# PV in halves of 256 queries, two head groups summed in one PSUM bank, and two VectorE reads one pair later

### What is the reference?

```python
# attention: 16 heads of 8 features, softmax over all 512 keys
attn = softmax(einsum('bhnd,bhmd->bhnm', q * SCALE, k))
out = einsum('bhnm,bhmd->bhnd', attn, v) @ w_proj + b_proj
# ffn of layer 0: top 1 of 8 experts, at most N // E positions each, counted over all sequences
logits = x @ Wr + br
mask = one_hot(argmax(softmax(logits)), E)
pos = cumsum(mask, axis=0) * mask          # a position past the capacity is dropped
# ffn of layer 1: gated, inputs and weights rounded to blockwise FP4
h = silu(fp4_linear(x, w_gate)) * fp4_linear(x, w_up)
out = fp4_linear(h, w_down)
```

### What does the change do?

A block's PV is always issued in two halves of 256 queries, 4 and 6 steps after its last pair was exponentiated (PVLAG is 4 and the case of whole blocks is gone; before, a block went whole 2 steps after, wherever scores of another tile were still being computed). Two groups are summed in one bank: within their 32 columns of weights the second group's values stand 8 columns further, and each has its own column of ones, so the bank is transposed, its sums inverted and its values scaled once per two groups. VectorE reads the projection and the logits two steps after TensorE's step, if scores run there. The tables move projection, routing and two of each four expert products by some steps.

```diff
-PVLAG = 2
+PVLAG = 4
+WITH = 2
-ATTENTION = [(at + 16 * g, (kind, g)) for g in range(G) for at, kind in (
-    (15, "negsplit"), (19, "neg"), (44, "o"), (46, "osum"), (48, "oscale"))] + [(98, ("oback",)), (100, ("proj",))]
+ATTENTION = [(at + 16 * g, (kind, g)) for g in range(G) for at, kind in ((15, "negsplit"), (19, "neg"))]
+ATTENTION += [(at + 16 * (WITH * f + WITH - 1), (kind, f)) for f in range(G // WITH) for at, kind in (
+    (48, "o"), (50, "osum"), (52, "oscale"))] + [(102, ("oback",)), (104, ("proj",))]
-ROUTE = [(102, ("stats", 2)), (104, ("ln", 2)), (113, ("xT", 2)), (117, ("logits",)), (119, ("top",)),
-         (121, ("argmax",)), (123, ("tally",))]
-EXPERTS = [(122, ("gate",)), (124, ("maskT",)), (124, ("xg",)), (128, ("xgT",))]
-EXPERTS += [(U * (2 + e // 4) + (6, 26, 43, 57)[e % 4], ("h", e)) for e in range(E)]
+ROUTE = [(108, ("stats", 2)), (110, ("ln", 2)), (119, ("xT", 2)), (123, ("logits",)), (125, ("top",)),
+         (127, ("argmax",)), (129, ("tally",))]
+EXPERTS = [(128, ("gate",)), (130, ("maskT",)), (130, ("xg",)), (134, ("xgT",))]
+EXPERTS += [(U * (2 + e // 4) + (14, 28, 45, 59)[e % 4], ("h", e)) for e in range(E)]
...
 def columns_at(step):
     found = []
     for half in range(2):
         at = tile_at(step, LAG + PVLAG + 2 * half)
         if at and at[1] % HG == HG - 1:
-            whole = tile_at(step - 2 * half, 0) is not None
-            if not (whole and half):
-                found.append((at[0], at[1] // HG, slice(HALF * half, T if whole else HALF * (half + 1))))
+            found.append((at[0], at[1] // HG, slice(HALF * half, HALF * (half + 1))))
     return found
+def vector_reads_at(step):
+    def late(at, piece):
+        return piece[0] in ("proj", "logits") and tile_at(at, 0) is not None
+    return ([(step - 2, piece, unit) for piece, unit in AT_STEP.get(step - 2, []) if late(step - 2, piece)]
+            + [(step, piece, unit) for piece, unit in AT_STEP[step] if not late(step, piece)])
...
-        vx = [sb(f"vx{s}", [P, NT, H, 32]) for s in range(2)]
+        vx_wide = [sb(f"vx{s}", [P, DH * (WITH - 1) + NT * H * SQUARE]) for s in range(2)]
+        vx = [wide[:, DH * (WITH - 1):].rearrange("p (t h j) -> p t h j", t=NT, j=SQUARE) for wide in vx_wide]
...
+        def window(slot, kt, h):
+            at = DH * (WITH - 1) + SQUARE * (H * kt + h) - DH * (h // HG % WITH)
+            return vx_wide[slot][:, at:at + SQUARE]
+        def ones_of(slot):
+            return [vx[slot][:, :, HG * g:HG * (g + 1), at:at + 1]
+                    for g in range(G) for at in [WITH * DH + g % WITH - DH * (g % WITH)]]
...
-                        if kt == 0 and upto("o", unit, g) > 1:
-                            pe.wait_ge(pv_read, upto("o", unit, g) - 1)
+                        if kt == 0 and g % WITH == 0 and upto("o", unit, g // WITH) > 1:
+                            pe.wait_ge(pv_read, upto("o", unit, g // WITH) - 1)
...
                     for hh in range(HG):
-                        last = te.matmul(ps_pv[32 * hh:32 * (hh + 1), cols], vx[unit % 2][:, kt, HG * g + hh, :],
-                                         prob[:, b % P_RING, hh, cols], start=(kt == cols.start == 0),
-                                         stop=(kt == NT - 1 and cols.stop == T))
+                        last = te.matmul(ps_pv[SQUARE * hh:SQUARE * (hh + 1), cols],
+                                         window(unit % 2, kt, HG * g + hh), prob[:, b % P_RING, hh, cols],
+                                         start=(g % WITH == kt == cols.start == 0),
+                                         stop=(g % WITH == WITH - 1 and kt == NT - 1 and cols.stop == T))
...
-                for piece, unit in AT_STEP[step]:
+                for at, piece, unit in vector_reads_at(step):
...
-                        ve.reciprocal(rsum[:], pv_turned[:, :, DH]).then_inc(rsum_ready, 1)
+                        ve.reciprocal(rsum[:], pv_turned[:, :, WITH * DH:WITH * (DH + 1)]).then_inc(rsum_ready, 1)
...
-                        ve.tensor_tensor(o_sb[:, :, DH * g:DH * (g + 1)], pv_turned[:, :, 0:DH], bcast(rsum[:], DH),
-                                         ALU.mult).then_inc(o_scaled, 1)
+                        values = slice(WITH * DH * f, WITH * DH * (f + 1))
+                        ve.tensor_tensor(o_sb[:, :, values].rearrange("p b (n d) -> p b n d", n=WITH),
+                                         pv_turned[:, :, 0:WITH * DH].rearrange("p b (n d) -> p b n d", n=WITH),
+                                         bcast(rsum[:], DH), ALU.mult).then_inc(o_scaled, 1)
...
```

More of the change, by code:

```diff
@@ L64 @@
 ] + [(-33 + 7 * g, ("rows", g)) for g in range(G)]
-ROUTE = [(102, ("stats", 2)), (104, ("ln", 2)), (113, ("xT", 2)), (117, ("logits",)), (119, ("top",)),
-         (121, ("argmax",)), (123, ("tally",))]
-EXPERTS = [(122, ("gate",)), (124, ("maskT",)), (124, ("xg",)), (128, ("xgT",))]
-EXPERTS += [(U * (2 + e // 4) + (6, 26, 43, 57)[e % 4], ("h", e)) for e in range(E)]
-YSTEP = (U * 4 + 6, U * 4 + 43, (LAST - 1) * U + 101, (LAST - 1) * U + 101)
+ROUTE = [(108, ("stats", 2)), (110, ("ln", 2)), (119, ("xT", 2)), (123, ("logits",)), (125, ("top",)),
+         (127, ("argmax",)), (129, ("tally",))]
+EXPERTS = [(128, ("gate",)), (130, ("maskT",)), (130, ("xg",)), (134, ("xgT",))]
+EXPERTS += [(U * (2 + e // 4) + (14, 28, 45, 59)[e % 4], ("h", e)) for e in range(E)]
+YSTEP = (U * 4 + 6, U * 4 + 43, (LAST - 1) * U + 107, (LAST - 1) * U + 107)
 EXPERTS += [(YSTEP[t], ("y", t)) for t in range(NT)]
@@ L88 @@
 ]
-WEIGHTS = [(65, ("wscale",)), (67, ("wval",)), (78, ("wmagic",)), (80, ("wround",)), (103, ("wT", 0)), (118, ("wT", 1)),
-           (122, ("wT", 2))]
+WEIGHTS = [(65, ("wscale",)), (67, ("wval",)), (78, ("wmagic",)), (80, ("wround",)), (109, ("wT", 0)), (124, ("wT", 1)),
+           (128, ("wT", 2))]
 LATER = [(22, ("loads", 0)), (38, ("loads", 1)), (U + 6, ("biases", 0)), (2 * U + 6, ("biases", 1)),
@@ L101 @@
     OWN: [(-57, ("warm", 14, "consts")), (-23, ("warm", 30, "v"))],
-    LAST - 1: [(99, ("warm", 5, "turned")), (112, ("warm", 4, "rstd2")), (114, ("warm", 3, "xn2")),
-               (118, ("warm", 5, "logits"))],
+    LAST - 1: [(99, ("warm", 5, "turned")), (118, ("warm", 4, "rstd2")), (120, ("warm", 3, "xn2")),
+               (124, ("warm", 5, "logits"))],
     LAST: [(-59, ("warm", 7, "count")), (-43, ("warm", 5, "stats1")), (-39, ("warm", 4, "rstd1")),
@@ L311, in two_layers @@
         pv_turned = sb("pv_turned", [P, T // SQUARE, SQUARE])
-        rsum = sb("rsum", [P, T // SQUARE])
+        rsum = sb("rsum", [P, T // SQUARE, WITH])
         o_sb = sb("o_sb", [P, T // SQUARE, SQUARE])
@@ L673, in other_constants @@
                 for n in range(2):
-                    gp.memset(vx[n][:], 0.0)
+                    gp.memset(vx_wide[n][:], 0.0)
                     pool.drain()
-                    gp.memset(vx[n][:, :, :, DH:DH + 1], 1.0).then_inc(rows_fixed, 1)
+                    for ones in ones_of(n):
+                        last = gp.memset(ones, 1.0)
+                    last.then_inc(rows_fixed, 1)
                 gp.memset(upto_here[:], 1.0)
@@ L869, in event @@
                     "consts": (consts_ready, N_FIRST),
-                    "turned": (pv_read, upto("o", unit, G - 1)),
+                    "turned": (pv_read, upto("o", unit, G // WITH - 1)),
                     "v": (qkv_weights_in, 16 * len(qkv_loads)), "xn2": (xn_ready[2], LAST),
@@ L1139, in _ @@
                     if kind == "o":
[L1140 to L1146, removed]
+                        f = piece[1]
+                        dve.wait_ge(block_done, upto("block", unit, NT * WITH * (f + 1) - 1))
+                        if upto("o", unit, f) > 1:
+                            dve.wait_ge(o_scaled, upto("o", unit, f) - 1)
                         ve.transpose(pv_turned[:].rearrange("p b j -> p (b j)"), ps_pv[:]).then_inc(pv_read, 1)
@@ L1150, in _ @@
                         dve.wait_ge(pv_read, upto("o", unit, piece[1]))
-                        ve.reciprocal(rsum[:], pv_turned[:, :, DH]).then_inc(rsum_ready, 1)
+                        ve.reciprocal(rsum[:], pv_turned[:, :, WITH * DH:WITH * (DH + 1)]).then_inc(rsum_ready, 1)
                     if kind == "oscale":
-                        g = piece[1]
-                        dve.wait_ge(rsum_ready, upto("o", unit, g))
-                        ve.tensor_tensor(o_sb[:, :, DH * g:DH * (g + 1)], pv_turned[:, :, 0:DH], bcast(rsum[:], DH),
-                                         ALU.mult).then_inc(o_scaled, 1)
+                        f = piece[1]
+                        dve.wait_ge(rsum_ready, upto("o", unit, f))
+                        values = slice(WITH * DH * f, WITH * DH * (f + 1))
+                        ve.tensor_tensor(o_sb[:, :, values].rearrange("p b (n d) -> p b n d", n=WITH),
+                                         pv_turned[:, :, 0:WITH * DH].rearrange("p b (n d) -> p b n d", n=WITH),
```

(7 more changed lines are left out.)

### Where does the old version spend its time?

How to read it: one execution, slowest core, us unless ns; L and a number is a source line. 1 busy time by engine, 2 the same in 40 slices (tenths; PEclk the granted TensorE clock), 3 DMA queues, 4 the chain that set the end, 5 groups by cost and what they waited for, 6 DMA issues and landing times.

```text
span 586.6 us, 9999 instructions; the slowest of 8 cores (582.7 to 586.6 us)
## 1 busy us (share of the span) xinstructions
PE 473.5 (81%) x3133; PEld 159.1 (27%) x3133; DVE 462.2 (79%) x772; ACT 361.7 (62%) x690; POOL 180.9 (31%) x319
## 2 busy tenths in 40 slices
PE   5988688878898989888898788877887944778685
PEld 2422122322332232324223222311222610112243
DVE  6698698988889799888989898999992548791566
ACT  2127587778777878676787688677687120578111
POOL 7163035325332630353164136300316130000013
PEclk8899899999999999999999899999999995799989
DMA  1324301320131033012212300310000014000000
GB/s 36 86 48 134 77 20 24 66 51 2 31 69 40 1 66 74 2 29 62 50 39 48 69 23 19 71 32 3 2 1 3 1 26 92 2 2 2 1 1 18
DMA packets 24914, 20.85 MB, mean 36 GB/s; under 512 B 7512, under 2 KB 22432, under 8 KB 24864
## 3 DMA queue, kind: packets, MB, share of 16 engines
q1 hardware_dynamic: 24864, 20.23, 14.9%
HBM read 4.43 MB, written 0.26 MB: 8 GB/s over the span
## 4 chain that ended last, share of the span: by engine, by line
PE 50%; DVE 12%; ACT 11%; SPq 10%; issue 10%; DMA 4%; POOLq 2%; POOL 0%; DVEq 0%; ACTq 0%
PE ps_pv L937 19%; PE ps_ring L923 11%; ACT prob L770 10%; PE ps_s L904 7%; DVE negmax L1109 5%; SPq L636 5%; DMA qkx<-negT 4%; SPq L650 3%; PE ps_ring L978 3%; PE ps_pv L864 2%; PE ps_ring L1019 1%; SPq L639 1%; DVE stats L1128 1%; DVE pv_turned L1147 1%; PE ps_ring L1026 1%
## 5 line engine op out<-in xcount | busy, mean ns | idle before, releaser
L770 ACT ACTIVATE prob<-ps_ring 128x512 f32<-128x512 f32 x576 | 312.5, 594 | 103.7 <-PE ps_ring L923 96.5
L1109 DVE TENSOR_REDUCE negmax<-ps_s 128x2 f32<-128x1024 f32 x288 | 341.4, 1206 | 39.7 <-PE ps_s L904 38.0
L937 PE MATMUL ps_pv<-prob,vx 128*32 128x512 f32 (+1 forms) x1264 | 158.2, 573 | 4.3 <-ACT prob L770 1.2
L923 PE MATMUL ps_ring<-qkx 64*128 64x512 bf16 x576 | 112.8, 383 | 57.6 <-ACT prob L770 45.3
L904 PE MATMUL ps_s<-qkx 64*128 64x512 bf16 x576 | 115.8, 399 | 23.0 <-DVE negmax L1109 15.5
L904 PEld LDWEIGHTS ps_s<-qkx 64*128 64x128 bf16 x576 | 27.9, 94 | 150.7 <-issue 79.3
L481 POOL TENSOR_TENSOR negparts<-negmax,one 128x16 bf16<-128x16 f32 x36 | 8.0, 222 | 193.1 <-DVE negmax L1109 193.0
L923 PEld LDWEIGHTS ps_ring<-qkx 64*128 64x128 bf16 x576 | 33.7, 94 | 113.3 <-issue 89.9
L864 PE MATMUL ps_pv<-zeros,identb 128*128 128x512 bf16 x168 | 46.1, 409 | 13.9 <-POOL identb L668 2.6
L1147 DVE STREAM_TRANSPOSE pv_turned<-ps_pv 128x512 f32<-128x512 f32 x36 | 25.7, 713 | 36.6 <-PE ps_pv L937 34.9
L706 POOL TENSOR_SCALAR var_eps<-moments 128x4 f32<-128x4 f32 x18 | 4.2, 235 | 121.5 <-DVE moments L1135 121.5
(11 more groups left out here) (197 smaller groups left out, 393.5 us busy)
## 6 DMA issues: line engine op xcount, KB each, us to landing
qkx<-parts SPq DMA_DIRECT2D x216, 64.0 KB, 2.0
qkx<-negT SPq DMA_DIRECT2D x144, 3.0 KB
x_before<-in_x SPq DMA_DIRECT2D x8, 256.0 KB, 2.9
w_sb<-in_w SPq DMA_DIRECT2D x2, 512.0 KB
qkx<-zeros SPq DMA_DIRECT2D x28, 32.0 KB, 1.9
out<-prob SPq DMA_DIRECT2D x2, 128.0 KB, 1.7
raw<-in_wd SPq DMA_DIRECT2D x1, 176.0 KB, 2.5
wv<-in_wv SPq DMA_DIRECT2D x2, 64.0 KB, 3.0
```

The lines of the kernel that those rows point to most:

```text
L770: sc.activation(prob[:, b % P_RING, hh, :], ps_side[bank], ACT.Exp).then_inc(copied[bank], 1)
L923: te.matmul(ps_side[bank], kx[slot][rows, h2, P * kt:P * (kt + 1)], qx[slot][rows, h2, :], start=True, stop=True).then_inc(filled[bank], 1)
L937: last = te.matmul(ps_pv[32 * hh:32 * (hh + 1), cols], vx[unit % 2][:, kt, HG * g + hh, :], prob[:, b % P_RING, hh, cols], start=(kt == co ...
L1109: ve.tensor_reduce(negmax[:, unit % 2, u + 1 - PAIR:u + 1], ps_s[pair_place(unit, u)][:], X, ALU.max, negate=True).then_inc(max_done, 1)
```

### How long did it take before?

| | before |
|---|---|
| median of 3 runs | 588.23 us (588.0 to 589.13) |
| the profiled execution | 588.52 us, span of its slowest core 586.6 us |
| spans of the 8 cores | 582.7 to 586.6 us |
| TensorE busy | 473.5 us (81%) |
| VectorE busy | 462.2 us (79%) |
| ScalarE busy | 361.7 us (62%) |
| GpSimd busy | 180.9 us (31%) |
| chain that ended last | TensorE 50%, VectorE 12%, ScalarE 11%, SyncE queue 10%, issue 10% |

### Did it help?

Run time went up by 5.6%.

| | before | after |
|---|---|---|
| median of 4 runs | 588.68 us (588.0 to 589.39) | 621.03 us (620.09 to 621.95) |
| ratio, 95% interval | | 1.0555 (1.0536 to 1.0573) |
| span of the slowest core in the profile | 586.6 us | 620.0 us |
| mean granted clock of the cores in the profile | 0.962 to 0.968 | 0.926 to 0.939 |

The kernel became 5.5% slower. From the page of the kernel after: the busy time of the engines, then the new PV (L961, L937 of before) and the transposition of its bank (L1172, L1147 of before).

The account below looks back on a forecast made before the run. The prediction held that no engine is full in the long middle, where TensorE and ScalarE alternate. It counted 4 us saved per sequence over seven and a half sequences, 30 us, giving 558 us, range 541 to 576.

Parts of the forecast that it names:

- the sum: Over seven and a half sequences of 54 us: 4 us saved per sequence, 30 us in all, at most 7 us a sequence.
- strongest way to a slower kernel: TensorE stalls 1.2 us each on bank and ring, four times a sequence, even spread worthless: some 36 us more; slower 0.08.
- shared PV bank: Two groups share one bank whose transposition must be over two steps later; TensorE might stall 1.2 us for it.
- the ring: Projection and logits hold a ring bank one pair longer; TensorE might stall 1.2 us for it.
- the even spread of PV: Long middle: half a PV at every pair instead of a whole at every second; clean blocks 0.3 to 0.4 us less.
- clean block: Undisturbed block in the long middle, repeating after 2.87 us; forecast to fall to 2.45 to 2.6 us.
- waits for ScalarE: In an undisturbed block TensorE waits 0.56 us and 0.26 us for ScalarE to free ring banks.
- halves cost half: PV halves of 256 queries: sixteen instructions took 1.07 us, so about 0.53 us of PV a pair.
- VectorE's shorter work: Per sequence, two transposes fewer, 1.4 us, from VectorE's busy 48.1 us, leaving a floor near 47 us.

### Why was the prediction wrong?

It forecast 558 us for a change that took 621.03 us, where the kernel before takes 588.68 us.

**The main cause: GpSimd splits a group's row maxima too late.** The change moves the routing's layernorm six steps later, from step 40 to step 46 of the following sequence, because the projection comes later. GpSimd works in program order and has the split of the third group's maxima at step 47. The layernorm and the residual with bias stood ahead of that split before the change too, but there GpSimd was done with all three in time, in one sequence 1.8 us before TensorE used the split. After the change it works on the two from 232.18 to 237.42 in one sequence of the trace, while the data of the split were there at about 233.5. TensorE waited 29.0 us for it in eight stops of up to 4.6 us (0.9 us in one stop before), and after one such stop its granted clock was 0.54 for 3.50 us and a PV half took 1.08 us for 0.64. With that one layernorm put two steps later, behind the split, the changed kernel took 593.35 us and the wait was 3.0 us: 27.7 of the 32.4 us lost. The moved tables alone, in the kernel before, took 631.66 us with 26.5 us of the same wait. That GpSimd runs its queue strictly in order is also what the Trainium skill says ("TensorE: Matmul & The Clock Gate", section "Architectural detail: the array is 16× 32×32, not 1× 128×128"); the trace agrees, with 3.9 us of delay behind it.

**The step that failed first: the sum never followed the moved tables.** The prediction summed TensorE and VectorE and gave GpSimd, busy for 31% of the span, no term; the moved tables stood in it at nothing. GpSimd was idle 11.00 us before the layernorm, and the collision lay within the next 6.6 us. Its strongest way to a slower kernel (600 us or more) named stalls at the shared PV bank and at the ring, not this one; that it too gave a time over 600 us is luck.

**The step that failed second: 4 us a sequence from the even spread of PV.** The prediction read 2.87 us for a clean block, of which 0.82 us are waits for ScalarE, took 0.3 to 0.4 us off it, and counted 4 us a sequence, 30 us in all. The clean part came out a little better than the 2.45 to 2.6 us forecast: with halves a clean pair took 1.18 us, 2.35 us a block. And the waits for ScalarE were won: in the kernel before with PV in halves and no table of the routing moved, they fell from 45.3 to 6.5 us. But that kernel took 590.28 us beside 586.85 us, ratio 1.0051 (1.0033 to 1.0069), because two other terms took the 38.8 us back.

One is "halves cost half". The prediction read it from two halves that ran back to back late in the kernel, in 1.07 us. Between scores and transposed scores a half holds TensorE for 0.57 us, so two take 1.14 us where a whole PV takes 1.00 us, and TensorE's busy time rose by 21.0 us, from 473.5 to 494.5 us. TensorE was then busy through the whole of a clean pair, and what else it does comes on top: the product for q made its pair 1.0 us longer. In the kernel before, that product of 1.13 us lengthened its block by 0.32 us only, for it ran in a pair without PV, in TensorE's wait for ScalarE. With halves the block with that product takes 2.16 + 1.18 = 3.34 us (its pair and a clean one), and before 3.19 us.

The other is the PV bank. With halves alone, four groups a sequence each in its own turn, PV of the next group starts two steps after the last half, and TensorE waited 21.8 us for VectorE's transposition, 21.3 us more than before, one stop of 1.57 us being followed by the lower clock again.

**The shared bank was slower to come free, as the prediction's way to a slower kernel said, but for less.** There it put 1.2 us on each of four stalls a sequence, 36 us. TensorE waited 14.1 us for the transposition of the PV bank after the change (0.5 us before), in sixteen stops; VectorE's reads of projection and logits one pair later cost nothing: in their own step again they made 593.71 us of 593.35 us.

**VectorE's shorter work did not count.** Two transposes fewer a sequence are real (25.7 to 12.7 us in all), and VectorE was busy 450.1 us instead of 462.2. With the layernorm behind the split it was busy 448.5 us, and the kernel was still not faster than before.

**What stays open.** The changed kernel with the layernorm put behind the split, and with the routing's argmax and tally also moved behind the transposition of the bank, took 589.44 us, 0.5% over the kernel before. TensorE still waited 14.7 us there for the layernorm's result, which the later layernorm delays, and 10.9 us for the PV bank. Whether these and the unused room of VectorE could be won, by a later transposition of that result or by a second PV bank, was not tried.

### What carries over to other kernels?

When a change moves entries of a schedule, follow every engine's queue past the new place, the least busy one above all: an engine with 30% of busy time can hold the critical datum behind 5 us of work that came one step earlier in its program. Before counting a wait in a loop as time to be won, look at the iterations that carry other work: if they are hardly longer than clean ones, there the wait is already in use. Price a split burst where it will stand, between other work, and not from pieces that ran back to back: the 0.14 us a block came to an estimated 18 us of TensorE's time here. Splitting a burst also moves its end, so count the slack of what reads the result.

### What did the runs show of the hardware?

These stops of TensorE were paid twice. After 3.52 us without a product its granted clock was 0.54 over the next 3.50 us, mostly the lower of its two levels, and a PV half took 1.08 us for 0.64; after a stop of 4.20 us, ending at 119.24 in the same trace, it was 0.59 over 3.46 us. In the kernel with halves alone a stop of 1.57 us, after a stretch that was not full, was followed by halves of 0.99 and 1.08 us as well, at a clock of 0.53 over 3.60 us. With the layernorm put behind the split TensorE's busy time fell by 12.6 us, from 506.2 to 493.6 us, beside the 26.0 us of waits. Where the moved tables alone cost 44 us, the waits for the split that the profile names were 26.5 us.

A half of PV (eight instructions of 256 columns) between other products held TensorE for 0.57 us and a whole one (eight of 512) for 1.00 us, each from its start to the start of the next instruction at the full clock.
